# Index transfers that convert, low halves on VectorE, and a new order of work, in a fused attention and lookup-FFN kernel

### What is the reference?

```python
x = hidden_states[0]                                  # 2048 x 256, float32
# attention over 64 latent keys: 16 heads of 16, the 4 largest logits of each head
Q, V = ln(x) @ Wq.T + bq, ln(x) @ Wv.T + bv
top, at = top_k(einsum('bhtd,lhd->bhtl', Q, latent) / 4, 4)
weighted = sum(softmax(top) * latent[at])
x = x + ln((weighted + V) @ Wo.T + bo)
# FFN whose weights are looked up in a table of 16 values by int32 indices
gate, up = (ln(x) @ lut[gate_idx].T), (ln(x) @ lut[up_idx].T)   # 688 wide
x = x + ln((silu(gate) * up) @ lut[down_idx].T)
```

### What does the change do?

Pool now issues the index transfers: one for each piece, which converts int32 to bf16 on the way into the first 32 partitions; three transfers of SyncE's queue copy it to the other three blocks. There are eight slots for indices, where there were three. ScalarE's conversion is gone, and the masks are compared with a value per partition. All low halves of x, q and attention are made on VectorE, in all groups. Pool picks for the first tile of every group, VectorE for the second. The lists of all engines have a new order.

```diff
-SLOTS = 3
+SLOTS = 8
-POOL_PICKS = {(0, 0), (0, 1), (1, 0), (1, 1), (2, 0), (2, 1)}
+POOL_PICKS = {(0, 0), (1, 0), (2, 0), (3, 0), (4, 0), (5, 0), (6, 0), (7, 0)}
-        idx = sb("idx", [P, SLOTS, NB, PW], I32)
-        rep = [sb(f"rep{i}", [P, NB, PW], BF16) for i in range(2)]
+        rep = sb("rep", [P, SLOTS, NB, PW], BF16)
...
 @block.sync
-            def load_indices(i):
+            def repeat_indices(i):
                 w, at = PIECES[i][1], i % SLOTS
-                after(sp, s_rc, i - SLOTS + 1)
-                for v in range(NB):
-                    sp.dma_start(idx[v * RB:(v + 1) * RB, at, :, 0:w], idx_d[i, :, :, 0:w]).then_inc(s_i[at], 16)
+                sp.wait_ge(s_i[at], 16 * (i // SLOTS + 1))
+                for v in range(1, NB):
+                    sp.dma_start(rep[v * RB:(v + 1) * RB, at, :, 0:w], rep[0:RB, at, :, 0:w]).then_inc(s_rep[at], 16)
...
 @block.tensor
-            def x_rest(g):
-                if g == 0:
-                    pe.wait_ge(s_neg, 1)
-                pe.wait_ge(s_xThi, g + 1)
-                take_off(XT[:, :, :], xThi[:, g % 2, :, :], s_xTng)
-            def q_rest(g):
-                pe.wait_ge(s_qhi, g + 1)
-                take_off(Q[:, :, :], qhi[:, :, :], s_qng)
-            def attn_rest(g):
-                pe.wait_ge(s_ahi, g + 1)
-                take_off(X[:, :, :], ahi[:, :, :], s_ang)
...
             turn_x(0)
-            x_rest(0)
+            q(0)
             look_up(0, 0)
             look_up(0, 1)
-            q(0)
             look_up(0, 2)
             look_up(0, 3)
-            q_rest(0)
+            logits(0, 0)
+            logits(0, 1)
             look_up(1, 0)
...
 @block.scalar
-            def xT_lo(g):
-                act.wait_ge(s_xTng, g + 1)
-                first_part(xTlo[:, g % 2, :, :], XT, s_xTlo)
-            def q_lo(g):
-                act.wait_ge(s_qng, g + 1)
-                biased(qlo, Q, 0, s_qlo)
-            def attn_lo(g):
-                act.wait_ge(s_ang, g + 1)
-                biased(alo, X, 1, s_alo)
-            def convert(i):
-
-                w, at = PIECES[i][1], i % SLOTS
-                if i == 0:
-                    act.wait_ge(s_nv, NB)
-                after(act, s_hot, STEPS * (i - 1))
-                act.wait_ge(s_i[at], 16 * NB * (i // SLOTS + 1))
-                act.activation(rep[i % 2][:, :, 0:w], idx[:, at, :, 0:w], ACT.Identity, bias=nv[:, :]).then_inc(s_rc, 1)
...
 @block.vector
             def one_hot(i, s):
                 w = PIECES[i][1]
                 if s == 0:
-                    dve.wait_ge(s_rc, i + 1)
+                    dve.wait_ge(s_rep[i % SLOTS], 16 * (NB - 1) * (i // SLOTS + 1))
+                if i == 0 and s == 0:
+                    dve.wait_ge(s_sgt, STEPS * NB)
                 after(dve, s_used, STEPS * (i - 1) + s + 1)
-                dve.tensor_scalar(hot[:, s, :, 0:w], rep[i % 2][:, :, 0:w], float(NB * s), None, ALU.is_equal)\
+                dve.tensor_scalar(hot[:, s, :, 0:w], rep[:, i % SLOTS, :, 0:w], sought[:, s:s + 1], None, ALU.is_equal)\
                    .then_inc(s_hot, 1)
+            def sought_values():
+                for v in range(NB):
+                    rows = slice(v * RB, (v + 1) * RB)
+                    for s in range(STEPS):
+                        dve.memset(sought[rows, s:s + 1], float(NB * s + v)).then_inc(s_sgt, 1)
...
 @block.gpsimd
+            def load_indices(i):
+
+                w, at = PIECES[i][1], i % SLOTS
+                after(pool, s_hot, STEPS * (i - SLOTS + 1))
+                pool.dma_start(rep[0:RB, at, :, 0:w], idx_d[i, :, :, 0:w]).then_inc(s_i[at], 16)
...
+            load_indices(0)
             constants()
-            pads()
+            load_indices(1)
+            load_indices(2)
             rstds_x0()
             norm_x(0)
-            stationaries()
+            load_indices(3)
             wq_lo()
             blocks_lo()
+            stationaries()
             rstds("x", 1)
+            pads()
             norm_x(1)
```

More of the change, by code:

```diff
@@ L162, in build @@
         s_i = [sem(f"indices_loaded_{i}") for i in range(SLOTS)]
+        s_rep = [sem(f"indices_repeated_{i}") for i in range(SLOTS)]
         s_v = sem("lut_loaded")
@@ L305, in _ @@
                 sp.dma_start(bo32[r:r + 1, :], bo_d.rearrange("(a n) -> a n", a=1)).then_inc(s_wo, 16)
+            repeat_indices(3)
             load_x(2)
-            load_indices(3)
+            repeat_indices(4)
+            repeat_indices(5)
             load_x(3)
-            for i in range(4, NP):
-                load_indices(i)
+            repeat_indices(6)
+            repeat_indices(7)
+            repeat_indices(8)
             for g in range(G):
@@ L551, in _ @@
             look_up(6, 2)
-            v(1)
-            look_up(6, 3)
-            weigh(1)
[L555 to L559, removed]
-            attn_out(1)
[L561 to L566, removed]
+            look_up(6, 3)
+            logits(2, 0)
+            logits(2, 1)
+            turn_residual(0)
+            weights_rest(6)
+            gate_up(0, 0)
+            look_up(7, 0)
+            turn_probs(1, 0)
+            v(1)
+            gate_up(0, 1)
+            turn_probs(1, 1)
+            look_up(7, 1)
+            look_up(7, 2)
+            turn_x(3)
+            weigh(1)
+            gate_up(0, 2)
+            look_up(7, 3)
+            q(3)
+            gate_up(0, 3)
+            weights_rest(7)
+            attn_out(1)
             logits(3, 0)
-            look_up(7, 3)
             logits(3, 1)
+            gate_up(0, 4)
+            look_up(8, 0)
             turn_probs(2, 0)
[L571 to L578, removed]
             look_up(8, 1)
             look_up(8, 2)
+            turn_x(4)
             look_up(8, 3)
+            turn_residual(1)
+            turn_probs(2, 1)
+            gate_up(0, 5)
             v(2)
@@ L655, in _ @@
+            q(7)
+            gate_up(4, 1)
+            attn_out(5)
+            logits(7, 0)
             down(3, 1)
-            gate_up(3, 4)
+            gate_up(4, 2)
             down(3, 2)
-            gate_up(3, 5)
-            q(7)
-            attn_out(5)
+            turn_probs(6, 0)
+            gate_up(4, 3)
+            logits(7, 1)
             down(3, 3)
-            gate_up(4, 0)
+            gate_up(4, 4)
             down(3, 4)
-            logits(7, 0)
-            gate_up(4, 1)
+            turn_residual(5)
@@ L666, in _ @@
             down(3, 5)
[L667 to L670, removed]
             turn_probs(6, 1)
-            gate_up(4, 3)
+            gate_up(4, 5)
+            v(6)
+            gate_up(5, 0)
+            weigh(6)
+            gate_up(5, 1)
             down(4, 0)
+            attn_out(6)
             down(4, 1)
[L675 to L678, removed]
             down(4, 2)
-            attn_out(6)
+            gate_up(5, 2)
@@ L960, in _ @@
-            ffn_weights_lo(1)
-            convert(3)
             ffn_weights_lo(2)
             mean_x(3)
+            squares_x(3)
+            logits(1, 0)
+            exps(0, 1)
+            ffn_weights_hi(3)
             logits(1, 1)
-            squares_x(3)
-            convert(4)
+            ffn_weights_lo(3)
+            ffn_weights_hi(4)
             probs_turned(0, 0)
+            probs_turned(0, 1)
             mean_x(4)
+            top_exps(1, 0)
+            attn_hi(0)
+            ffn_weights_lo(4)
@@ L969, in _ @@
+            ffn_weights_hi(5)
+            exps(1, 0)
+            xT_hi(2)
+            squares_attn(0)
+            ffn_weights_lo(5)
+            top_exps(1, 1)
+            q_hi(2)
+            squares_residual(0)
+            centre_down(6)
+            logits(2, 0)
+            ffn_weights_hi(6)
+            rT_hi(0)
+            exps(1, 1)
+            ffn_weights_lo(6)
+            tanh(0, 0)
             squares_x(4)
-            convert(5)
-            top_exps(1, 0)
-            probs_turned(0, 1)
@@ L993, in _ @@
-            logits(2, 1)
-            ffn_weights_hi(5)
-            probs_turned(1, 0)
-            ffn_weights_lo(5)
+            logits(2, 1)
+            probs_turned(1, 0)
+            tanh(0, 1)
+            top_exps(2, 0)
+            probs_turned(1, 1)
+            h_hi(0, 0)
+            xT_hi(3)
+            exps(2, 0)
+            attn_hi(1)
+            top_exps(2, 1)
+            centre_down(7)
+            tanh(0, 2)
+            ffn_weights_hi(7)
+            q_hi(3)
+            ffn_weights_lo(7)
@@ new lines, in _ @@
+            exps(2, 1)
+            squares_attn(1)
+            logits(3, 0)
+            squares_x(5)
+            tanh(0, 3)
+            h_hi(0, 1)
+            squares_residual(1)
+            probs_turned(2, 0)
+            tanh(0, 4)
+            h_hi(0, 2)
+            logits(3, 1)
+            rT_hi(1)
+            h_hi(0, 3)
+            probs_turned(2, 1)
+            tanh(0, 5)
+            centre_down(8)
+            ffn_weights_hi(8)
+            top_exps(3, 0)
```

(380 more changed lines are left out.)

653 lines of the change are left out of this document (231 added, 422 removed).

### Where does the old version spend its time?

The page is one execution under the profiler, slowest core; times in us unless marked ns, Lnnn a source line. Parts: engine busy times, 40 slices in busy tenths (PEclk is TensorE's granted clock), DMA queues, the critical chain, the costliest instruction groups (busy, mean ns, idle before and its releaser), DMA issues.

```text
span 251.8 us, 6276 instructions
## 1 busy us (share of the span) xinstructions
PE 223.7 (89%) x2072; PEld 189.5 (75%) x2072; DVE 203.1 (81%) x1024; ACT 185.9 (74%) x455; POOL 182.2 (72%) x215
## 2 busy tenths in 40 slices
PE   0399952989699999999999999999999999999991
PEld 0164651536466869699989989998999998999980
DVE  6256999999899969976999999999999975266441
ACT  2669899999999969797876866786587684465541
POOL 5280569999999979958897897599669965175451
PEclk9999977699959999999999999999999999999998
DMA  6999995991000000000010010001001001001011
GB/s 163 250 220 273 235 229 114 217 220 31 3 0 5 0 0 3 4 0 0 4 43 3 0 46 0 3 3 44 0 3 44 0 3 42 3 0 43 3 43 42
DMA packets 8100, 14.70 MB, mean 58 GB/s; under 512 B 1282, under 2 KB 7044, under 8 KB 7044
## 3 DMA queue, kind: packets, MB, share of 16 engines
q1 hardware_dynamic: 8068, 14.30, 23.9%
HBM read 12.20 MB, written 2.10 MB: 57 GB/s over the span
## 4 chain that ended last, share of the span: by engine, by line
PE 68%; ACT 3%; DVE 1%; issue 0%; POOL 0%; POOLq 0%; DVEq 0%; ACTq 0%
PE GU L321 9%; PE GU L323 8%; PE GU L322 8%; PE LP L388 5%; PE Y L321 4%; PE Y L478 4%; PE LP L379 4%; PE Y L322 3%; PE Y L323 3%; PE X L321 3%; PE X L408 3%; PE X L322 3%; PE X L323 3%; PE Y L464 2%; PE X L328 2%; PE LP L328 1%
## 5 line engine op out<-in xcount | busy, mean ns | idle before, releaser
L1782 POOL TENSOR_TENSOR hlo<-gates,hhi 128x256 fp32r<-128x256 f32 (+1 forms) x48 | 39.4, 824 | 23.6 <-ACT hhi L735 23.6
L321 PE MATMUL GU<-rThi,fhi 128*128 128x256 f32 x176 | 51.1, 290 | 0.0
L323 PE MATMUL GU<-rThi,flo 128*128 128x256 f32 x176 | 49.5, 281 | 0.0
L322 PE MATMUL GU<-rTlo,fhi 128*128 128x256 f32 x176 | 49.4, 281 | 0.0
L1331 DVE TENSOR_SCALAR hot<-rep 128x2048 bf16<-128x2048 bf16 (+1 forms) x36 | 36.4, 1029 | 9.6 <-ACT rep L872 9.6
L1280 DVE MAX8 m<-lg 128x8 f32<-128x68 f32 x256 | 37.7, 218 | 3.3 <-ACT lg L778 3.3
L1775 POOL TENSOR_TENSOR pr<-pr,r 128x1024 f32<-128x1024 f32 x16 | 31.7, 1983 | 5.5 <-ACT pr L786 5.4
L321 PEld LDWEIGHTS GU<-rThi,fhi 128*128 128x128 f32 x176 | 33.1, 188 | 2.1 <-issue 1.7
L322 PEld LDWEIGHTS GU<-rTlo,fhi 128*128 128x128 f32 x176 | 33.1, 188 | 0.2
L1315 DVE SCALAR_TENSOR_TENSOR gates<-gates,GU 128x256 f32<-128x256 f32 (+1 forms) x48 | 20.0, 416 | 16.5 <-ACT gates L853 16.2
L323 PEld LDWEIGHTS GU<-rThi,flo 128*128 128x128 f32 x176 | 33.1, 188 | 0.0
(11 more groups left out here) (153 smaller groups left out, 696.2 us busy)
## 6 DMA issues: line engine op xcount, KB each, us to landing
idx<-idx_in SPq DMA_DIRECT2D x32, 256.0 KB, 7.5
out<-idx SPq DMA_DIRECT2D x8, 256.0 KB, 2.2
x<-x_in SPq DMA_DIRECT2D x1, 1024.0 KB, 18.7
x<-x_in SPq DMA_DIRECT2D x2, 256.0 KB, 4.9
x<-x_in SPq DMA_DIRECT2D x1, 512.0 KB, 13.4
idx<-idx_in SPq DMA_DIRECT2D x4, 128.0 KB, 12.0
pT<-wq_in SPq DMA_DIRECT2D x1, 256.0 KB, 6.3
pT<-lb_in SPq DMA_DIRECT2D x1, 256.0 KB, 6.3
```

Of the source, the lines that this page charges most:

```text
L321: pe.matmul(out, lh, rh, start=first, stop=False, skip_group_check=True)
L322: pe.matmul(out, lh, rl, start=False, stop=False, skip_group_check=True)
L323: return pe.matmul(out, ll, rh, start=False, stop=last, skip_group_check=True)
L1782: pool.tensor_tensor(hlo[0:rows, f, :], h32[0:rows, f % 2, :], hhi[0:rows, f, :].bitcast(F32), ALU.subtract).then_inc(s_hlo, 1)
```

### What were the times without the change?

| | |
|---|---|
| median of 3 runs | 252.91 us (252.47 to 253.63) |
| the profiled execution's own time | 253.55 us |
| its span in the profile | 251.8 us |
| TensorE (PE) busy | 223.7 us (89%) |
| VectorE (DVE) busy | 203.1 us (81%) |
| ScalarE (ACT) busy | 185.9 us (74%) |
| Pool busy | 182.2 us (72%) |

### What did the forecast say?

The prediction took TensorE to set the end, with the lost time lying before about 100 us. Its sum was 252.9 - 7 (products) - 3 (earlier start, shorter gaps) + 3 (new waits) = 246 us, between 240 and 253.

### Did it help?

Faster: a run takes 2.7% less time than it did.

The changed kernel took 246.06 us (median of four, 245.92 to 246.16) against 252.78 us; the ratio is 0.973, with a 95% interval of 0.970 to 0.975. It is faster, by 6.7 us.

The account below looks back on a forecast made before the run.

Parts of the forecast that it names:

- the 7 us set for the products: TensorE, groups 0 to 4: 15 products of minus the identity, 0.49 us each, go away, about 7 us saved.
- the low clock: TensorE's granted clock before the change: 0.84 between 25 and 57 us, 0.92 between 57 and 100 us.
- up to 17 us more before 100 us: VectorE: low halves, 13 us in all, and three picking products of 1.25 us in groups 0 to 2 are added.
- the ninth conversion: ScalarE: one of nine index conversions of 2.0 us, 18 us together, that go away; VectorE had waited 9.6 us for them.
- an earlier start and shorter gaps: bf16 indices let the first masks start some 2 us earlier; with shorter gaps, 3 us off the time.
- new waits: TensorE: 3 us more allowed, as only part of VectorE's surplus can slide into the late stretch.
- The strongest way to the other side: Full VectorE delivers masks and low halves late, TensorE loses most of 13 us: 259 us; slower had 0.13.

### Why was the prediction right in its time, and where its reasons were not?

The time was forecast as 246 us and measured as 246.06, and the direction was right. That the figure is met so closely is luck: the 7 us set for the products cost 1.3 to 4.6 us when they were put back, and the order of the lists, which decides between a gain and a loss, had no term.

**The main cause.** The gain comes from moving work and rewriting the lists of all engines together; none of the kernels tried with a part of it was faster than the kernel before, 252.8 us. With the low halves on VectorE, the new index path and the new picks put into the old order, the kernel took 277.1 us; in the new order it took 246.1. With the new order and the new picks, but the old halves and index path, its runs took 271.7 to 276.8, and with all but the new picks 256.0. Alone in the old order the low halves cost 5.3 us (258.0), the index path 0.7 (253.4), both 9.7 (262.4), and the picks 18 (270.8). What the order does is seen in a wait: with all parts in the old order VectorE stood 14.4 us for Pool's shift before it could mark the first tiles, in the new order 0.3 us. So TensorE's time without work stayed at 27.0 us (28.1 before) instead of 51.6. Of the 7.7 us by which the profiled span became shorter, 6.6 are TensorE's busy time and 1.1 time without work. The prediction had a term for each moved piece of work and none for the order, so it was right for a reason that it did not state. The moved steps were tried at one place each, so how much of the losses a better place would have saved is not shown.

**The 7 us of products.** The step was: 15 products of minus the identity, 0.49 us each, fall away, so about 7 us of TensorE. The busy time did fall by 6.6 us, but the products are only a part. Fifteen products of the same length, of zeros, put back into the changed kernel with no new data to wait for, cost 2 us in the median: 1.3 to 2.2 us in three runs with a mean granted clock of 0.989 to 0.991, and 4.6 in a fourth with 0.975. By the distance of products in a gap-free stretch they are 3.6 us of work, an estimate; the 0.49 us are a mean of recorded lengths, and in such a stretch recorded lengths overlap (at 256 columns they are 0.28 us, with starts 0.12 us apart). The other 3 us of the fall are, by an estimate too, the clock: the granted clock was 0.84 and 0.92 in the stretches from 25 to 57 and 57 to 100 us before, and 0.89 and 0.96 after, so that 8.6 us of full clock lost became 5.2. These are spells at 1.2 instead of 2.4 GHz, and in the slices they lie in or right behind those in which TensorE paused. What they are worth in time is not shown: of thirteen executions of the kernel before, two with a mean clock of 0.959 took 252.4 and 252.5 us, and five with 0.976 took 252.4 to 252.9. The prediction read the low clock, but gave it a price only in the way that goes wrong.

**VectorE, up to 17 us more before 100 us.** The pieces were sized right: 0.69 us for a low half of x, 0.48 for each half of q, 1.27 for a pick. (On ScalarE the ninth conversion, half as wide, took 1.1 us and not 2.0, so the nine were 17.1 us instead of 18; the forecast does not hang on it.) The sum for VectorE was not: VectorE's busy time up to 100 us grew from 83.5 to 91.5 us, 8 us, and over the whole span by 0.7. The masks, which the prediction left as they were, took 28.8 us in all instead of 36.4. The picks are a cause of that: alone in the old order they brought the masks from 36.4 to 30.8, put in beside the other two parts from 41.5 to 34.5, and undone in the new order from 28.8 to 32.5. In groups 0 to 2, while masks are made, Pool has three picking products of 2.4 us less. The total also moves without them, to 38.3 with the low halves alone and to 39.2 with the index path alone, and which Pool instruction a mask meets is one reason.

How a mask is made longer is seen in the kernel before, in the instructions in order of time on VectorE and then on Pool (start, length, engine, line, operation):

```profile
44.44 0.68 DVE L1331 TENSOR_SCALAR hot<-rep 128x2048 bf16<-128x2048 bf16 x1
...
45.56 2.77 DVE L1331 TENSOR_SCALAR hot<-rep 128x2048 bf16<-128x2048 bf16 x1
```
```profile
44.40 1.06 POOL L1735 TENSOR_SCALAR xn<-x,nm,rstd_x 128x256 f32<-128x256 f32 x1
45.42 2.36 POOL L1770 TENSOR_TENSOR pr<-pr,marked 128x1024 f32<-128x1024 f32 x1
```

The second mask starts while Pool multiplies two tensors, and ends 0.55 us after that product ends (45.42 + 2.36 = 47.78, 45.56 + 2.77 = 48.33): it stood still. A normalisation, which reads one tensor, can do the same. One that started 0.21 us ahead of a mask held it up, and the mask again ended 0.55 us after it:

```profile
73.46 0.89 DVE L1331 TENSOR_SCALAR hot<-rep 128x2048 bf16<-128x2048 bf16 x1
```
```profile
73.25 0.55 POOL L1735 TENSOR_SCALAR xn<-x,nm,rstd_x 128x256 f32<-128x256 f32 x1
```

The normalisation at 44.40 started only 0.04 us ahead of its mask, and there the mask kept its 0.68 us and Pool was the slower one, 1.06 us where two normalisations took 1.10 us with no mask near. The Trainium skill, on its page "SBUF — State Buffer" (section "SBUF: two separate sides"), says that a VectorE instruction in a two-port performance mode and an instruction of Pool take a shared pair of ports as an exclusive lock, which whoever starts first holds for the whole instruction. The masks that ended 0.55 us after Pool agree with it; for a start 0.04 us apart the trace does not show who took the ports first.

**The earlier start and the waits.** The prediction set 3 us for an earlier start and shorter gaps against 3 us of new waits. TensorE's time without work moved by 1.1 us, so the two nearly cancelled. There was no earlier start: the first mask began at 11.4 us before and at 11.5 after, and TensorE's first product at 7.1 in both. What came were shorter gaps: VectorE waited 1.4 instead of 9.6 us for indices, and the last mask began at 88.4 instead of 95.9 us. The two terms were sized from the length of a conversion and from VectorE's full stretch; neither was a measurement of what the new lists would do.

**The strongest way to the other side.** It was said that VectorE, in order and already full, would deliver masks and halves late, at 259 us. That is what happens in the old order: with the low halves alone moved the kernel took 258.0 us, VectorE was busy 42.9 of the 43.0 us from 57 to 100, and TensorE waited 5.8 us for low halves of q and 4.6 us for masks. In the kernel as changed TensorE waited 2.8 us for low halves of q, and no wait of its matrix products for masks is listed.

### What carries over to other kernels?

Where every engine follows a fixed list and several are nearly full, the price of moving a step is not its length but what the steps behind it in the same list wait for; here a part that cost 5 us alone and a part that cost 18 us alone belonged to a gain of 6.7 us once the lists were written for them. So when such a change is judged, count as a term of its own which steps of the receiving engine stand between two others that wait for it, and don't judge a part by adding it to lists made for another split. Where busy time is to be saved on TensorE, price products by the distance of their starts and look at the granted clock: part of the saving in busy time may be the clock, and the time need not follow it.

### What did the runs show of the hardware that was not expected?

- A mask of 128 x 2048 bf16 took 0.68 us undisturbed. Behind a Pool instruction that had started earlier it stood still and ended 0.55 us after that instruction: 2.77 us behind a product of two tensors, 0.89 us behind a normalisation with 0.21 us of lead. The time of standing still counts as busy.
- Where the normalisation's lead was only 0.04 us, the mask kept its 0.68 us, and the normalisation took 1.06 us instead of about 0.55.
- Fifteen products of some 0.24 us, added, raised TensorE's busy time by 0.6 us in an execution with a mean granted clock of 0.989, against 0.973 without them; in a run with 0.975 the time grew by 4.6 us.
- A mask whose value to compare with is read per partition took 0.75 us where nothing on Pool was near, one with a constant 0.69 us.
